# Where a convolution's last division is finished: a fused convolution, attention and experts kernel on one core

**Profile.** One profiled execution on the slowest core, in us unless ns is written; L12 is line 12 of the kernel. 1 busy time (PEld: TensorE's weight loads), 2 busy tenths in 40 slices (PEclk: granted clock), 3 DMA queues, 4 the chain that ended last, 5 costly groups with the idle time before them and its releaser, 6 DMA issues. The chain is left out here.

```text
span 1941.7 us, 33831 instructions
## 1 busy us (share of the span) xinstructions
PE 1695.3 (87%) x13143; PEld 622.5 (32%) x13143; DVE 1198.4 (62%) x1798; ACT 1176.5 (61%) x1605; POOL 702.6 (36%) x401
## 2 busy tenths in 40 slices
PE   4468778778765789999999999999988999999998
PEld 1011111111111434433443443344343334433333
DVE  3239999999985576666666666666265445453433
ACT  3699999999942445454544454444464556566655
POOL 0798988988857310000000000000130114322222
PEclk9799999999987689999999999999997999999999
DMA  2121201211212210000000000100121000010000
GB/s 99 82 104 46 84 35 50 84 40 46 85 64 88 100 34 16 16 15 15 16 12 15 15 15 14 49 15 16 36 76 24 6 5 8 8 41 8 9 8 9
DMA packets 27712, 73.27 MB, mean 38 GB/s; under 512 B 6968, under 2 KB 16184, under 8 KB 26160
## 3 DMA queue, kind: packets, MB, share of 16 engines
q1 hardware_dynamic: 27280, 68.18, 11.0%
q10 hardware_dynamic: 288, 3.09, 0.4%
HBM read 47.84 MB, written 13.62 MB: 32 GB/s over the span
## 5 line engine op out<-in xcount | busy, mean ns | idle before, releaser
L1361 DVE TENSOR_REDUCE at_mpart<-at_ps_m 128x1 f32<-128x384 f32 (+3 forms) x800 | 396.4, 556 | 164.8 <-PE at_ps_m L1071 164.2
L1214 ACT ACTIVATE at_prob<-at_ps_s 128x896 f32<-128x896 f32 x336 | 305.0, 917 | 315.7 <-PE at_ps_s L1089 307.5
L411 POOL TENSOR_TENSOR cm_diff<-front 128x1792 f32<-128x1792 f32 x98 | 320.6, 3275 | 66.8 <-POOLq L113 37.6
L477 DVE TENSOR_TENSOR cm_prod<-cm_ps_ev,win 128x1792 f32<-128x1792 f32 x168 | 333.3, 2018 | 9.8 <-PE cm_ps_acc L642 5.2
L1906 ACT ACTIVATE ge_hid<-ge_ps,ffn 128x448 f32<-128x448 f32 x448 | 249.7, 634 | 122.6 <-PE ge_ps L1770 122.5
L1110 PE MATMUL at_ps_a<-at_prob,win 128*64 128x448 f32 x1344 | 290.0, 552 | 0.0
L1089 PE MATMUL at_ps_s<-vh,front 64*128 64x448 f16 x1344 | 252.1, 352 | 13.8 <-ACT at_prob L1214 7.8
L642 PE MATMUL cm_ps_acc<-cm_prod,cst 128*32 128x504 f32 x1456 | 200.0, 623 | 60.5 <-DVE cm_prod L477 27.0
L1089 PE MATMUL at_ps_s<-vl,front 64*128 64x448 f16 x1344 | 251.3, 351 | 0.0
L1009 POOL TENSOR_TENSOR attn<-attn 64x448 f32<-64x448 f32 x27 | 30.5, 1128 | 485.7 <-DMA attn<-attn 485.7
L1747 PE MATMUL ge_ps<-ge_hid,ffn 128*64 128x448 f32 x896 | 194.6, 555 | 0.5 <-DVE ge_part L2088 0.4
(11 more groups left out here) (232 smaller groups left out, 1964.4 us busy)
## 6 DMA issues: line engine op xcount, KB each, us to landing
win<-x_dram SPq DMA_DIRECT2D x28, 868.0 KB
at_rden<-rden_dram SPq DMA_DIRECT2D x27, 224.0 KB, 3.2
x_dram<-win SPq DMA_DIRECT2D x4, 962.0 KB
conv_out<-cm_cout SPq DMA_DIRECT2D x28, 112.0 KB, 3.6
win<-x SPq DMA_DIRECT2D x2, 1568.0 KB, 12.7
t_dram<-front SPq DMA_DIRECT2D x2, 1568.0 KB, 7.4
attn<-attn SPq DMA_DIRECT2D x28, 112.0 KB, 2.3
front<-t_dram SPq DMA_DIRECT2D x2, 1568.0 KB, 7.6
```

What stands on the lines that cost most here:

```text
L411: pool.tensor_tensor(diff[:, s % ND, 0:n, :].rearrange("p n (r c) -> p n r c", c=W), a.rearrange("p n (r c) -> p n r c", c=W), b, ALU.subt ...
L477: v.tensor_tensor(halves_of(s)[:, hs, :, 0:CH].rearrange("p s (r c) -> p s r c", c=W), ev.rearrange("p s (r c) -> p s r c", c=W), window_o ...
L1214: act.activation(prob_of(s)[0:w, 0:a, :], ps_s[0:w, (s + 1 - par) % 2, 0:a, 0:CH], ACT.Exp).then_inc(exp_done, 1)
L1361: v.tensor_reduce(mpart[0:w, a, part:part + 1], ps_m[0:w, j % RB, 0:rough_columns(e)], AX.X, ALU.max).then_inc(rough_max, 1)
```

**Old kernel.**

| | us |
|---|---|
| median of 3 runs | 1947.26 |
| the 3 runs | 1944.82 to 1948.8 |
| the profiled execution | 1944.76 |
| its span | 1941.7 |
| TensorE busy | 1695.3 |
| VectorE busy | 1198.4 |
| ScalarE busy | 1176.5 |
| GpSimd busy | 702.6 |

**Reference program.**

```python
x = x + conv(groupnorm(x))          # a 7x7 involution: 49 taps, weights by a small MLP and a softmax over taps
t = tokens(x)                       # 4 images of 3136 tokens with 64 channels
t = t + attention(layernorm(t))     # scores a_i + b_j + (x*wc) x^T, softmax, then gates z, r, f
t = t + experts(layernorm(t))       # top 2 of 8 experts, hidden 256, exact gelu
```

**Modification.** It has several parts.

- **Edges.** After six of seven chunks VectorE copies the column edges of their rows and the top rows; after the seventh the rest. The four DMAs of `x3` move from the end of `conv_prepare` to the start of SyncE's list in `conv_main`. A first ACTIVATE is put ahead on ScalarE. TensorE gets matmuls whose result nobody reads: 6 behind the transpose of the weights, 3 behind the moments, each of 448 columns.
- **Last division.** For the last chunk the steps behind `sums_out` move to the attention block: VectorE inverts, ScalarE places (ahead of its turns), TensorE widens at g = 1, VectorE multiplies straight from PSUM, SyncE stores and fetches. The last chunk's adds come at g = 5. `cout` and `rden_q` become buffers of the whole kernel, and `cout` is used again as `total`.
- **GpSimd's add** of pair 1 moves to the attention block, ahead of its powers.
- **Projections.** `proj` holds both copies side by side: one matmul of 64 x 128 in place of two of 64 x 64; for image 0, 128 x 128 with zeroed rows (`proj_first`).
- **Matmuls nobody reads**, 128 columns each: 4 before each of 7 turns back, 4 before the projections of image 0, 2 in each of the 13 steps of i = 0, 8 at the head of i = 1. Turns of g = 5 and 6 come behind the turns back of g = 3 and 4.
- **Halves.** `stack` sends the high halves of an image before the low ones, and TensorE waits for them separately.
- **Experts' weights.** The load moves from ScalarE's first place to SyncE's list, behind the last reciprocals. `halves` and `den` share memory with `best`, so VectorE's wait for `divided` comes ahead of the routing.

```diff
-                sp.wait_ge(padded, 1)
-                for b in range(B):
-                    sp.dma_start(dst, x3st[32 * b:32 * b + 32, :, :]).then_inc(x3_sent, 16)
...
+                v.wait_ge(evac_done, 4 * (NCH - 1))
+                link(sides(PAD, LATE))
+                for d in range(PAD):
+                    v.tensor_copy(x2v[:, d, :], x2v[:, 2 * PAD - d, :])
+                    v.tensor_copy(x3v[:, :, d, :], x3v[:, :, 2 * PAD - d, :])
                 v.wait_ge(evac_done, 4 * NCH)
...
+                link(sides(LATE, PAD + H))
...
+                act.wait_ge(c_in, 16)
+                act.activation(first[:, :], vec("b1"), ACT.Identity, bias=vec("b2"))
...
+                def keep_running(times):
+                    for _ in range(times):
+                        pe.matmul(psx[:, 1, 3, 0:CH], mat("ident"), cst[:, 0:CH], start=True, stop=True)
...
+                keep_running(6)
...
+                keep_running(3)
...
-            return c if k == 0 and 0 <= c < NCH else None
+            return c if k == 0 and 0 <= c < (NCH - 1 if d in (WIDE_D, MUL_D) else NCH) else None
...
+                pool.wait_ge(tres_in[0], 32)
+                pool.tensor_tensor(tres[:, 0, early], tres[:, 0, early], xa[:, 0, early],
+                                   ALU.add).then_inc(early_added, 1)
...
+                c = NCH - 1
+                sp.wait_ge(last_out, 1)
+                for r in range(4):
+                    sp.dma_start(dst, cout[32 * r:32 * r + 32, :, :]).then_inc(last_sent, 16)
+                sp.wait_ge(last_sent, 64)
+                for t in range(PAIRS):
+                    sp.dma_start(tres[:, t, c * CH:PIX], ...).then_inc(last_in[t], 16)
...
+                pool.wait_ge(tres_in[1], 32)
+                pool.tensor_tensor(tres[:, 1, early], tres[:, 1, early], xa[:, 1, early],
+                                   ALU.add).then_inc(early_added, 1)
...
+                    if b == 0:
+                        pe.matmul(bank, proj_first[:, :], xhat[:, 0, columns_of(k)], start=True,
+                                  stop=True).then_inc(v_done, 1)
+                        return
...
+                    pe.matmul(bank, proj[image, :], xhat[image, b // 2, columns_of(k)], start=True, stop=True,
+                              tile_position=(64 * (b % 2), 0)).then_inc(v_done, 1)
...
-                    if g < NG:
+                    if g < NG - 2:
                         turn(0, g)
+                    if g == 1:
+                        pe.wait_ge(lanes_placed, 1)
+                        pe.matmul(ps_s[:, 1, 0, 0:CH], mat("tap_sum_all"), rden[:, :], start=True,
+                                  stop=True).then_inc(widened, 1)
                     if g >= 2:
+                        keep_running(ps_s[:, 1, 1, :], 4)
                         turn_back(0, g - 2)
+                    if NG - 2 <= g < NG:
+                        turn(0, g)
...
+                        if not attend or i == 1 and s == 0:
+                            keep_running(ps_a, 2 if not attend else 8)
...
+                v.memset(rden[:, :], 0.0).then_inc(lanes_zero, 1)
+                v.reciprocal(rden_q[:, :, :], rden_q[:, :, :]).then_inc(lanes_inverted, 1)
...
+                    if g == 1:
+                        v.wait_ge(widened, 1)
+                        v.tensor_tensor(cout[:, :, :], wide, cout[:, :, :], ALU.mult).then_inc(last_out, 1)
+                    if g == NG - 2:
+                        for t in range(PAIRS):
+                            add(t)
...
                 sp.dma_start(rden[:, :], rden_dram.broadcast_to([128, CH])).then_inc(rden_in, 16)
+                sp.dma_start(ffn[:, :], ffn_c).then_inc(ffn_in, 16)
                 sp.dma_start(tres[:, 1, :], t1_dram[1]).then_inc(in_t[1], 16)
...
-                act.dma_start(ffn[:, :], ffn_c).then_inc(ffn_in, 16)
```

More of the change, by code:

```diff
@@ L371, in fetch @@
                         .then_inc(arrived, 16)
+                for b in range(B):
+                    dst = bass.AP(tensor=x3_dram.tensor, offset=b * NH * SP * STAGE,
+                                  ap=[[STAGE, 4], [SP * STAGE, NH], [4 * STAGE, 2], [1, STAGE]])
+                    sp.dma_start(dst, x3st[32 * b:32 * b + 32, :, :]).then_inc(x3_sent, 16)
                 sp.wait_ge(x3_sent, 64)
@@ L774, in attention @@
         added = sem("at_added")
+        lanes_zero = sem("at_lanes_zero")
+        lanes_inverted = sem("at_lanes_inverted")
+        lanes_placed = sem("at_lanes_placed")
+        widened = sem("at_widened")
+        last_out = sem("at_last_out")
+        last_sent = sem("at_last_sent")
+        last_in = [sem(f"at_last_in{t}") for t in range(PAIRS)]
         stored = [sem(f"at_stored{t}") for t in range(PAIRS)]
@@ L789, in attention @@
         spread = [sem(f"at_spread{b}") for b in range(B)]
+        spread_low = [sem(f"at_spread_low{b}") for b in range(B)]
         v_done = sem("at_v_done")
@@ L1021, in _, with keep_running @@
             def _(pe):
+                def keep_running(bank, times):
+                    for _ in range(times):
+                        pe.matmul(bank[:, 0:128], mat("ident"), mat("ident"), start=True, stop=True)
                 def turn(t, g):
@@ L1249, in first_half @@
                     act.activation(hi[t], xhat[:, t, :], ACT.Identity, scale=vec("keep")).then_inc(hi_done, 1)
+                act.wait_ge(lanes_inverted, 1)
+                act.wait_ge(lanes_zero, 1)
+                width = CH // NQ
+                for lane in range(NQ):
+                    part = slice(32 * lane, 32 * lane + 32)
+                    ins = act.copy(rden[part, lane * width:(lane + 1) * width],
+                                   rden_q[part, :, :].rearrange("p h n -> p (h n)"))
+                ins.then_inc(lanes_placed, 1)
                 for g in range(NG + 2):
-                    if g < NG:
+                    if g < NG - 2:
                         turn_out(0, g)
@@ L2035, in _ @@
                 v.wait_ge(wt_zero, 2)
-                v.wait_ge(divided, 1)
                 residual_of_gates(1, 0)
```

111 lines of the change are left out of this document (58 added, 53 removed).

**After the run.** Run time went down by 1.2%.

The kernel after runs in 1923.72 us (median of 4 runs, 1918.17 to 1925.98), the kernel before beside it in 1946.04 us: ratio 0.9884, 95% interval 0.9853 to 0.9914, a gain of about 22 us. I had said 1920, between 1909 and 1931. The profiled execution took 1925.18 us with a span of 1923.4, so it is one of the longer ones, and that before was 1.3 us under its median; against the span before it gained 18.3 us. The table goes by these two executions. "I said" adds up the prediction's steps from the start.

The account below looks back on a forecast made before the run. Joints between blocks, where no engine is full, were taken to delay all that follows. Gains of 5.5 + 10.7 + 3 + 2 + 0.5 + 4.5 = 26.2 us gave 1918.6, 1921 by the median, stated as 1920; range 1909 to 1931.

Parts of the forecast that it names:

- The preparation: Joint before the convolution: items sum to 7.3 us, but a gain of 5.5 arrives, between 2.4 and 7.3.
- (a): Preparation: the first ACTIVATE takes the table load early, which kept TensorE waiting; gain 0.8 us.
- (b): Preparation: nine idle matmuls remove the cold start of the first chunk of projections; gain 1.0 us, between 0 and 2.8.
- (c): Preparation's end: fewer edge copies stay behind the last chunk; gain 1.4 us, between 0.8 and 2.
- (d): Preparation's end: with SyncE's four DMA issues moved out of the block, GpSimd starts earlier; gain 4.1 us.
- the term of 5 us: First normalisation: of 11.7 us gained at the convolution's end, 5 are lost; the projections start 6.8 us earlier.
- The lock: Attention's start: GpSimd's second add keeps VectorE's setting of `proj` out; 3 us, between 0 and 3.5.
- plus 8.2: First normalisation: from the last turns' end at 638.4 to the first projection, 8.2 us as before, giving 646.6.
- The projections: Image 0's projections: full-array matmuls may raise the clock from 0.50 to 1.00; gain 4 us, between 0 and 5.4.
- i = 0: Attention's first round: full clock shortens TensorE's part, idle matmuls give back 6 us; gain 3, between -5 and 6.
- The rival that the convolution keeps only the windows' shift: Convolution: only 2.4 us of gain stay and the last chunk returns later still; 1925 us, chance 0.08.
- the other rivals: Low clock, 1929 us, chance 0.13; more than granted, 1912, 0.17; slower by idle matmuls, 0.03; nothing measurable, 0.03.

Follow-up runs that it names:

- e7: The kernel after without any of its idle matmuls: 1930.69 us, ratio 0.9918 to the kernel before.
- e8: The kernel after with image 0's projections as pairs of 64 x 64 again, idle matmuls kept: 1925.58 us, ratio 0.9887 to the kernel before.
- e2: The kernel after with x3's four stores issued inside the preparation's block again: 1919.49 us, ratio 0.9871 to the kernel before.
- e5: The kernel after with x3 stored in two parts, the 14 rows that chunk 0's windows read first: 1915.63 us, ratio 0.9845 to the kernel before.
- e4: The kernel after with GpSimd's second add behind the powers of pair 0, not ahead of them: 1929.01 us, ratio 0.9911 to the kernel before.
- e3: The kernel before with only the load of the 2 MB of feed-forward weights moved behind the last reciprocals' load: 1939.05 us, ratio 0.9966 to the kernel before.
- e6: The kernel after with GpSimd's second add cut into seven pieces, one behind each group's powers of pair 0: 1926.26 us, ratio 0.9899 to the kernel before.
- e1: The kernel after with each 32-partition transfer on the windows' way issued as four of 8 partitions: 1970.76 us, ratio 1.0130 to the kernel before.
- e12: The kernel after with x3's first rows stored first, second add behind pair 0's last normalisation, pair 1's sum stored later, first add cut: 1913.16 us, ratio 0.9837.

**Why the prediction was right, and where its steps were off.**

**The preparation: the size was off, 3.1 for 5.5.** By its own working the prediction had 5.9 (134.14 - 128.2). (a), 0.8 for the table load, brought 0.3 up to the last evacuation (it starts at 49.72, before at 50.00). (b), 1.0 for the nine idle matmuls, was worth nothing in the profiled execution: the first evacuation, free of the table load, still came at 31.75 (before 32.25). In e7, without them, it came at 31.68, in e8 at 29.79. There the low clock fell into the idle matmuls (three, 6 records, took 4.14 us, for 2.50 in the kernel after), in the kernel after into the first chunk. So (b) is 0 or 1.9. (c) brought 1.5 for 1.4, and (d) 4.55 for 4.1, since GpSimd now starts 0.29 us behind the copies (4.84 before). But x3's issue came only 1.46 us earlier and its landing 1.15, where I had 2.4. From issue to product the loads took 37.1 us, where I had 35.5. The cap that I set on the sum was right, and (d) disappeared into it: 0.8 of 4.1 (e2).

**Inside the convolution 1.35 us were lost,** which my steps don't have. I let VectorE's stall cost its own length and no more. TensorE's clock fell in it, and 1.6 us were lost in the first ten products, as said under e5.

**The convolution's end: 11.9 us for 11.7.** No run tests it alone, and little of it is left at the first projection: from GpSimd's add to there it took 42.05 us before and 38.91 after, 3.1 us less.

**The normalisation: the term of 5 us was 8.8.** From the block's start to the first projection it took 32.65 us where I had 28.8. Turn 5 came as I had worked out: its end at 20.7 us for 20.6. The lock was sized well, 3.51 us for 0.29, and it is on the path (2.8 us at turn 5, e4 against e2). What failed is the step from there, "plus 8.2", which I took over from the kernel before: it took 11.9 us. The change had moved the turns of groups 5 and 6 behind the turns back of groups 3 and 4, and I gave that no term. Turn 6 now waits for VectorE's normalisation of group 4, and this for the variance of group 5, and starts 4.1 us behind turn 5's end (0.8 before). That shows at full clock too: from turn 5's end to the first projection e2 took 10.2 us, 3.3 of them more between the two turns than before. Without idle matmuls it took 10.4 (e7). So 2.0 of the 3.7 us come with the order, as far as runs show that leave it as it is; none puts the old order back. The other 1.7 go with the clock, which dropped in the kernel after and not in e2. With 1.35 up to turn 5's end this makes the 3.0 us between the two. They are a draw, not a constant, and no term of mine had them but the 0 to +4 for the idle matmuls.

**The projections: 4.65 us for 4.** The timeline in the prediction had 6.7 us from first projection to rough products (6.80 measured) and ended at 11.6 us of gain; the sum took 10.7 and called the difference rounding. My reason was half wrong. I had the form lift the clock, since the other matmuls there are wide; e8 shows that it rises without the form too, when the idle matmuls are there.

**i = 0: 1.3 for 3; head of i = 1: 1.7 for 2,** by the first denominators' store (38.4 us behind the first score before, 36.7 after, 38.3 in e7). The clock was nearly full. i = 0 has TensorE busy for 27.8 of 35.8 us and VectorE for 25.9. I read this as each waiting for the other, so that a faster TensorE doesn't shorten it; no run tests that.

**Main loop: nothing for 0.5.** Most intervals between denominators took 24.97 to 25.00 us before and 25.01 to 25.05 after.

**Gates: 4.8 us up to the residual for 4.5, and 1.2 behind it,** both in e3 alone.

The profiled pair gained 18.3 us in span for 26.2: most steps up to i = 0 were put too high, and the range of 22 us took that in. The medians gained 22.3, since of the two profiled executions the one before was faster than its median and the one after slower. That 1920 lies 4 us from the median is partly luck of the draws: the profiled execution drew the late preparation (1.9) and the low clock in the normalisation (3.0), and the fastest of the four runs took 1918.17. The rival that the convolution keeps only the windows' shift came nearest to what the profile shows at the front (3.1 us for its 2.4, less the 1.35), the other rivals did not happen.

**What to carry to other kernels.**

- When two ways lead to one instruction, work out both before and after the change. Items summing to 7.3 us arrived as 3.1; a store cut so that what is needed first goes first (e5) gave another 3.3 there. And a stall costs more than its length when another engine's clock falls in it (1.6 us here).
- A long GpSimd instruction is a lock with a place. Ask what VectorE does from SBUF to SBUF in its length, put it beside work that reads PSUM, and check whose queue waits for its result: e4 won 2.8 us and lost them at the last normalisation, and in e6 SyncE's queue held the halves back.
- Reordering a queue moves the distance between its steps. A distance measured in the old order (8.2 us here) is no term for the new one (10.2 at full clock).
- Idle matmuls pay where TensorE is about to be the bound (projections, 4.6 us in the narrow form, 1.1 in the wide one), give little where two engines wait for each other (i = 0, 1.3), and where the clock may drop in spite of them they are a draw (2.4 us won or 0.6 lost in the first normalisation).

**What the hardware did that I had not expected.**

- Twice as many DMA engines moved less: stores at 0.47 of the engines and 89 GB/s, loads at 0.52 and 60, against 0.25 and 99 to 107 for transfers of 32 partitions. The copies of e1 also have fewer partitions each; what made them slow stays open.
- The same code falls into one of two lengths: the preparation ends at 52.4 or 54.3 (54.2 and 54.3 in the two kernels without idle matmuls), the first normalisation takes 29.6 or 32.7 us with the whole add, by where the low clock falls. In the attention's main loop the 6th and the 20th interval between denominators take 26.15 or 27.8 us; with that the loop varies from 702.3 to 707.2 us. What decides it stays open.
- VectorE's operations with one source in PSUM kept their 0.73 us beside GpSimd's add (e12); one on 64 x 128 elements from SBUF took 5.93 (e4). Beside GpSimd's powers two adds from SBUF kept their 1.15.
- Two copies of 1.8 KB took 7.5 us beside a load of 2 MB issued in the same instant, 1.7 without it.
